# Exponentials of a key group in two instructions, over two PSUM banks and over one

## The edit

The exponentials of a group become two instructions, one over the first two banks and one over the third. The semaphore that counts transposed scores and the one that counts exponentials now advance twice per group. TensorE starts the first two transposed matmuls of the next group after the first instruction, and the third matmul after the second. GpSimd waits for each part ahead of the select that works on it. All other waits on the two semaphores are rescaled.

```diff
             def causal(i, g):
 
-                pool.wait_ge(exp_set, G * i + g + 1)
-                pool.sem_inc(held, 1)
                 lo = PR[:, g % 3, 0:4 * S].rearrange("p (h q) -> p h q", h=REP)[:, :, 0:P]
                 up = PR[:, g % 3, 4 * S:].rearrange("p (h q) -> p h q", h=REP)
-                for v in (lo, up):
+                for b, v in enumerate((lo, up)):
+                    pool.wait_ge(exp_set, 2 * (G * i + g) + b + 1)
+                    pool.sem_inc(held, 1)
                     pool.affine_select(out=v, in_=v, compare_op=ALU.is_ge, fill=0.0, base=0,
                                        pattern=[[0, REP], [1, P]], channel_multiplier=-1).then_inc(causal_set, 1)
 
...
             def exps(i, g):
-                act.wait_ge(t_ps, G * i + g + 1)
-
                 act.wait_ge(pv_ps, G * i + (-1, 0, -2)[g] + 3 if g < 3 else G * i + g - 2 + 3)
-                act.activation(PR[:, g % 3, :], bank(TB, 3), ACT.Exp, scale=HD ** -0.5).then_inc(exp_set, 1)
+                for b, (first, n) in enumerate(((0, 2), (2, 1))):
+                    act.wait_ge(t_ps, 2 * (G * i + g) + b + 1)
+                    act.activation(PR[:, g % 3, first * 2 * S:(first + n) * 2 * S], bank(TB + first, n), ACT.Exp,
+                                   scale=HD ** -0.5).then_inc(exp_set, 1)
 
...
                 else:
-                    pe.wait_ge(exp_set, G * i + g)
+                    pe.wait_ge(exp_set, 2 * (G * i + g) - 1)
                 R = KROWS + MROWS
                 for b in range(2):
-                    pe.matmul(bank(TB + b), K[0:R, c, g, 0:P], Q[0:R, c, REP * g + 2 * b:REP * g + 2 * b + 2, :],
-                              start=True, stop=True)
+                    m = pe.matmul(bank(TB + b), K[0:R, c, g, 0:P], Q[0:R, c, REP * g + 2 * b:REP * g + 2 * b + 2, :],
+                                  start=True, stop=True)
+                m.then_inc(t_ps, 1)
+                if g > 0:
+                    pe.wait_ge(exp_set, 2 * (G * i + g))
                 pe.matmul(bank(TB + 2), K[0:R, c, g, P:S], Q[0:R, c, REP * g:REP * (g + 1), P:S],
                           start=True, stop=True).then_inc(t_ps, 1)
```

More of the change, by code:

```diff
@@ L617, in it @@
                         if has(i, 1, B):
-                            sp.wait_ge(t_ps, G * i - G // 2 * (1 - b))
+                            sp.wait_ge(t_ps, 2 * G * i - G * (1 - b))
                             sp.sem_inc(held, 1)
@@ L996, in it @@
                     if soft:
-                        pe.wait_ge(exp_set, G * i)
+                        pe.wait_ge(exp_set, 2 * G * i)
                     turn_x(i + 2)
```

## The computation

```python
attn = jnp.einsum('bhqd,bhkd->bhqk', q, k) * SCALE
causal = jnp.triu(jnp.ones((seq_len, seq_len), dtype=bool), k=1)
attn = jnp.where(causal, -jnp.inf, attn)
attn = jax.nn.softmax(attn, axis=-1)
out = jnp.einsum('bhqk,bhkd->bhqd', attn, v)
```

## The kernel as it stood

| | us |
|---|---|
| median of 3 runs | 1360.45 (1360.1 to 1361.45) |
| the profiled execution, its own time | 1359.39 |
| its span | 1357.7 |
| TensorE busy | 1230.1 (91%) |
| VectorE busy | 1019.8 (75%) |
| ScalarE busy | 715.8 (53%) |
| GpSimd busy | 531.4 (39%) |
| exponentials, line 750, 128 of them | 185.9 (1453 ns each) |
| causal selects, line 659, 256 of them | 159.0 (644 ns each) |

### Profiler output for the unedited kernel

How to read it: one execution, slowest core, us unless ns; L and a number is a source line. 1 busy time by engine, 2 the same in 40 slices (tenths; PEclk the granted TensorE clock), 3 DMA queues, 4 the chain that set the end, 5 groups by cost and what they waited for, 6 DMA issues and landing times. The chain is left out here.

```text
span 1357.7 us, 25523 instructions
## 1 busy us (share of the span) xinstructions
PE 1230.1 (91%) x8256; PEld 816.7 (60%) x8288; DVE 1019.8 (75%) x1964; ACT 715.8 (53%) x1058; POOL 531.4 (39%) x685
## 2 busy tenths in 40 slices
PE   4999989999658899999999999988659999999997
PEld 4887877888546666666666666644334444444443
DVE  4457476674656898898898888887458888888884
ACT  3523334122416666666666666654427666666664
POOL 6434232420246777777777777773300000000000
PEclk9999999999669899999999999998879999999998
DMA  7647655543386778778777667663145555555553
GB/s 233 250 113 240 155 185 193 123 136 124 109 142 123 153 166 170 142 146 145 145 145 135 123 126 138 125 124 74 45 132 132 131 140 140 143 127 135 138 137 86
DMA packets 193931, 192.40 MB, mean 142 GB/s; under 512 B 105212, under 2 KB 139132, under 8 KB 192182
## 3 DMA queue, kind: packets, MB, share of 16 engines
q1 hardware_dynamic: 183354, 163.52, 50.9%
q0 software_dynamic: 7680, 25.17, 7.6%
q10 hardware_dynamic: 2832, 2.89, 1.1%
HBM read 121.00 MB, written 48.76 MB: 125 GB/s over the span
## 5 line engine op out<-in xcount | busy, mean ns | idle before, releaser
L750 ACT ACTIVATE stage<-a_ps 128x1536 f32<-128x1536 f32 x128 | 185.9, 1453 | 47.1 <-PE a_ps L929 44.5
L659 POOL TENSOR_SCALAR_AFFINE_SELECT stage<-stage 128x512 f32<-128x512 f32 x256 | 159.0, 644 | 43.5 <-ACT stage L750 40.0
L1042 DVE TENSOR_REDUCE a_mx<-a_ps 128x4 f32<-128x1024 f32 x128 | 155.4, 1214 | 2.6 <-PE a_ps L913 2.5
L1345 PE MATMUL f_psG<-wgq,f_xq 128*128 128x512 bf16 x496 | 130.4, 382 | 18.0 <-DMA f_xq<-f_xb 13.1
L1351 PE MATMUL f_psU<-wuq,f_xq 128*128 128x512 bf16 x497 | 130.2, 381 | 0.8
L1363 PE MATMUL f_psD<-f_wdq,f_hq 128*128 128x512 bf16 x511 | 117.9, 384 | 5.9 <-DMA f_hq<-f_hs 5.8
L1408 DVE SCALAR_TENSOR_TENSOR f_hh<-f_th,f_psU 128x512 f32<-128x512 f32 x128 | 87.4, 683 | 43.8 <-ACT f_th L1323 34.9
L288 ACT ACTIVATE e_sq<-e_y 128x512 f32<-128x512 f32 x32 | 20.2, 632 | 187.2 <-DVE e_y L374 187.2
L1299 ACT ACTIVATE f_h<-f_hh,f_sc 128x1024 f16<-128x1024 f32 x64 | 73.0, 1142 | 84.2 <-DVE f_sc L1456 84.2
L256 PE MATMUL e_psY<-e_whi,e_xhi 128*128 128x512 f32 x384 | 107.5, 402 | 9.9 <-DVE e_xlo L369 9.9
L1039 DVE TENSOR_REDUCE a_mx<-a_ps 128x4 f32<-128x512 f32 x128 | 87.8, 686 | 37.5 <-PE a_ps L907 36.1
(11 more groups left out here) (154 smaller groups left out, 2667.2 us busy)
## 6 DMA issues: line engine op xcount, KB each, us to landing
a_Q<-pq_scratch SPq DMA_DIRECT2D x192, 128.0 KB
e_raw<-in_w_ffn SPq DMA_DIRECT2D x12, 1024.0 KB, 7.6
pq_scratch<-a_parts SPq DMA_DIRECT2D x32, 384.0 KB, 2.6
a_K<-pk_scratch SPq DMA_DIRECT2D x192, 48.0 KB
h_scratch<-e_h SPq DMA_DIRECT2D x32, 256.0 KB, 2.7
hb<-h_scratch SPq DMA_DIRECT2D x16, 512.0 KB, 7.1
stage<-h_scratch SPq DMA_DIRECT2D x16, 512.0 KB, 7.7
h_scratch<-stage SPq DMA_DIRECT2D x16, 512.0 KB, 7.2
```

The costliest lines, as they stand in the source:

```text
L659: pool.affine_select(out=v, in_=v, compare_op=ALU.is_ge, fill=0.0, base=0, pattern=[[0, REP], [1, P]], channel_multiplier=-1).then_inc(cau ...
L750: act.activation(PR[:, g % 3, :], bank(TB, 3), ACT.Exp, scale=HD ** -0.5).then_inc(exp_set, 1)
L1042: dve.reduce_max(mx[:, 1, REP * g:REP * (g + 1)], bank(SB + 1, 2).rearrange("p (h k) -> p h k", h=REP), axis=AX.X)\
L1345: m = pe.matmul(psG[:, n % 2, :], xq[:, u, k, :], wgq[:, k, n * D:(n + 1) * D], start=(k == 0), stop=(k == KD - 1))
```

## A guess before measuring

The ring of three PSUM banks between ScalarE and TensorE was taken to set the 2.36 us group period, with TensorE nearly full beside it. Savings of 9 us over 15 batch rows plus 3 us in the last gave 1349 us, range 1341 to 1357.

## Timing with the edit

Run time went down by 0.53%.

| | before | after |
|---|---|---|
| median, us | 1361.57 (1360.1 to 1363.06, 6 runs) | 1355.07 (1353.44 to 1359.47, 6 runs) |
| ratio, 95% interval | | 0.9947 (0.993 to 0.9964) |
| the profiled execution, its own time / span, us | 1359.39 / 1357.7 | 1359.47 / 1357.7 |
| ScalarE busy, us | 715.8 | 720.9 |

A forecast was written before the change was run, and what follows sets the result against it.

The forecast's parts named there:

- about 0.6 us of a batch row: Attention groups: none in first two, 0.1 us in five others, 0.2 to 0.3 us more after ScalarE's copies; times 15, 9 us.
- what a group saves reaches the end: Attention stage: TensorE's in-order project, output and score work follows without a gap, so group savings count, 9 us over 15 rows.
- The price of the second instruction: Split exponential on ScalarE: one more instruction costs 0.1 to 0.2 us per group, with room on average.
- The feared way to the other side: ScalarE's extra cost delays copies, VectorE's blends and maxima; each group 0.1 us longer, about 1368 us; chance of slower 0.06.
- The last batch row: Last attention row, no scores beside it: the ring alone sets 2.36 us, falling 0.4 us or more over some eight groups, 3 us.

## Review

### Why the prediction was right, and where it was not

Right: 1349 us was forecast, with a range of 1341 to 1357, and 1355.07 us was measured: faster, in the range, but with 6.5 us won against the 1361.57 us of the kernel before, where 12 us were forecast. That it came so near is in part luck: the steady batch rows brought far less than forecast, and the parts at the two ends of the pipeline brought more than was counted for them.

**Main cause of the gain.** One set of three PSUM banks passed between ScalarE and TensorE, and the change lets each start on the first two banks while the other still has the third. The distance from the start of a group's exponential to the next transposed scores fell from 1.50 to 1.18 us, and the eight slots of a steady batch row got 0.77 us shorter (17.72 to 16.95 us between the first and the last start of transposed scores). That part of the prediction, 0.1 us in an ordinary group after the first two, 0.2 to 0.3 us more where ScalarE's copies delay the exponential, about 0.6 us of a batch row, held in its terms: the distances between neighbouring starts got shorter by 0, 0.13, 0.14, 0.37, -0.02 and 0.15 us, the first figure for the first two distances together (5.66 us in both). As written, its terms add up to 0.7 to 0.8 us of a batch row and not to 0.6, and 0.77 us is what the slots saved. Both halves of the change have a share: with the gathering of denominators out of the way (see the next paragraph), a steady row took 35.34 us where TensorE waited for both instructions and 34.89 us where it started after the first, so the early start of its two matmuls is worth 0.45 us of a row; the other 0.33 us (35.67 to 35.34) come with the split itself, which lets the next exponential start after two matmuls.

**The step that failed: "what a group saves reaches the end".** It was argued from TensorE's queue, whose work follows without a gap behind the slots. GpSimd was left out of the sum. TensorE's last product with V needs the last causal select, and GpSimd comes to that one after a run of selects, rotary parts and a gathering of denominators that has no gap over 0.05 us but one of 0.2 to 0.3 us at its end: it ended 21.84 us into the batch row before and 21.85 us after. Before, it was done 0.25 us ahead of the product; after, TensorE stood for it for some 0.53 us of every steady row. So the steady batch row fell from 35.67 to 35.49 us, by 0.18 us and not 0.6, and twelve of them brought 2.1 us, where the prediction had 9 us for fifteen. With that gathering (1.0 us with its wait) put behind the last select in the changed kernel, the steady row took 34.89 us, the full 0.78 us less than before, and the kernel 1346.16 us, about 9 us less than the change alone; the same move in the kernel before brought nothing (ratio 1.0005, 0.998 to 1.003). That shows the order of GpSimd's work, and no other engine, to be where the expected gain of the steady rows went.

The Trainium skill, in Perfetto Trace Analysis, section Tensor Engine Instruction, says that ScalarE, VectorE and GpSimd take their instructions strictly in order. The trace agrees: the last select started at 729.30 us, right behind the gathering (728.32, 0.72 us and a wait of 0.27 us), though its exponential had ended at 727.76 us.

**The price of the second instruction** was put at 0.1 to 0.2 us. The pair takes 1.51 us where the one took 1.45 us, so it is 0.06 us. The Trainium skill, in Perfetto Trace Analysis, section Optimizing Scalar/DVE Operations, gives a ScalarE instruction on PSUM an overhead of about 51 ns; the 60 ns measured here lie near it. The feared way to the other side, VectorE's maxima pushed back by the longer work of ScalarE, did not occur: the matmuls that need all maxima of a row started 21.00 us into it, and 21.78 us before.

**The last batch row**, with no scores beside it, was forecast to gain 3 us, at least 0.4 us in each of some eight groups 2.36 us apart, and gained 3.24 (32.41 to 29.17 us). The size came right in part by luck. Only the last four of the seven distances between its exponentials were 2.36 us before, and they gained 1.40 us together, 0.35 us each; the first three were 2.98 to 3.00 us, with TensorE at 1.2 GHz (a pair of its transposed matmuls took 1.03 us there and 0.60 us at 2.4 GHz), and they gained 1.73 us. The other parts at the ends of the pipeline, for which the prediction had 0.6 us each as for any row, gained more: the row before the last 1.88 us, and the first two intervals together 1.99 us, of which some 0.9 us goes with TensorE's clock (36.60 us for the second interval in this trace of the kernel before, 35.71 us in one where the clock was higher) and not with the change. In all, the attention stage got 9.24 us shorter in the profiled pair, and 10.8 us shorter (560.12 to 549.32) in a second profile of the changed kernel.

**Between the 9 to 11 us in the stage and 6.5 us in the time** lie the stages that the change does not touch. From the start of the last row's rounding of its output (the copy to the TensorE format) to the end, the changed kernel needed 378.4 us (377.8 in a second profile) against 376.4 us. TensorE's granted clock shows in it. The profile by stretches, here the 5 us that begin 5.00 us behind the start of that rounding, for the changed kernel and then for the kernel before; the columns are the stretch, its length, the busy time and instructions of TensorE, its weight loads, VectorE, ScalarE and GpSimd, the granted clock as a share of 2.4 GHz, and DMA:

```profile
984.35:989.35 5.00, 5.00 (x16) 3.94 (x15) 0.69 (x1) 0.05 (x1) 0.00 (x0) 0.63 0.00 0
```

```profile
986.24:991.24 5.00, 5.00 (x20) 4.04 (x19) 0.69 (x1) 0.06 (x1) 0.00 (x0) 0.86 0.00 0
```

TensorE is busy throughout in both, after standing 5.29 us for VectorE in both, at a mean granted clock of 0.63 against 0.86 of full speed: four of its matmuls take 1.09 us at 2.4 GHz and took 1.91 us at 1.2 GHz, and more of them ran slow. The last output projection took 8.39 us (982.45 to 990.84) against 7.35 us (984.34 to 991.69), and the first two gate activations of the feed-forward stage came 3.25 us apart against 2.70 us: 1.6 of the 2.0 us. The changed kernel with TensorE waiting for both instructions took 376.5 us for the same rest, and with the gathering moved as well 378.2 us, so the loss is not tied to one form of the ring. The start of the attention stage was 7.35 us later in the profiled execution and 6.61 us later in the second; 6.0 and 5.4 us of that were there at the end of the embedding stage, whose code is the same. Other kernels with the two instructions were only 0.4 to 3.6 us late, and the kernel before with the gathering moved 0.9 us. What sets this start stays open.

### What to carry to other kernels

When a ring between two engines is opened, look at every engine that feeds the same row, not only at the two in the ring: one that runs without a gap from the start of the row to something that the others wait for is the next limit, however low its share over the span (39% here, and 73% of a steady batch row). Its slack is the distance from the end of its last instruction to the start of what waits for it (0.25 us, of which 0.06 us pass in any case), and that, not the saving in the slots, bounds what is won; work that nobody needs soon belongs behind the instruction that somebody waits for. And where a variant of a change costs nothing in time, the trace has to say whether the two are equal or are both held by a third thing: TensorE's start on two banks ahead of the third was worth 0.04 us of a row with GpSimd in the way and 0.45 us without.

### What the runs showed of the hardware that was not expected

Splitting a ScalarE exponential of 1536 columns into 1024 and 512 cost 0.06 us (1.45 to 1.51 us). The stages beside the one that was changed differed more between profiles than the gain in a steady row adds up to: the last addition of the bias in the embedding stage started between 340.3 and 346.3 us in seven profiles with the same code for that stage, and the rest after the attention stage took 376.4 to 376.5 us in three of them and 377.8 to 378.4 us in four. The difference goes with how long TensorE stayed at 1.2 GHz in the last output projection, which took 7.4 us in the three and 8.1 to 8.4 us in the four, after standing for VectorE in each.
